# Dividing the attention contexts by their sums on VectorE instead of GpSimd in an attention and expert layer

## The chip, the cores and the metric

The kernel runs on one core of a Trainium2 chip. The metric is the device time of one execution in microseconds (us). Engines are named as the profile names them: PE is TensorE (PEld its weight loads), DVE is VectorE, ACT is ScalarE, POOL is GpSimd, SP is SyncE, which here only issues transfers.

## The reference

For each of B=4 sequences of S=2048 tokens and D=256 features, a 16-head causal attention and then two experts out of eight, each with a layer norm before and after it and with a residual:

```python
x = x + _layernorm(attn(_layernorm(x), wq, bq, wk, bk, wv, bv, wo, bo))
x = x + _layernorm(ffn(_layernorm(x), Wr, br, W1, b1, W2, b2))
# attn: out = softmax(causal(q k^T) * SCALE) v, then out @ wo + bo   (16 heads of 16)
# ffn:  scores0 = x[:, 0, :] @ Wr + br; two best experts per sequence, chosen by token 0
#       h = gelu(x @ W1g + b1g); o = h @ W2g + b2g; mean over the two experts
```

## The kernel before

There are three stages. Stage A makes q, k and v. Stage B takes the scores, exponentiates them and sums the values; for each head it leaves an undivided context and the sum of the exponentials in DRAM (`out_sums`), and the inverses of the sums in `inverse_sums`. Stage C, the only one touched, begins at about 1694 us of the trace, and works on 16 chunks of 512 tokens, n = 4b + c (sequence b, chunk c of four). For one chunk it does, in this order of need:

- **Load and divide.** The contexts go to `c_cc` and the inverses, spread over the 16 rows of each head, to `c_inv` (both 128 x 1024 float32 per chunk, four buffers, one per c). The division is one product of the two, in place in `c_cc`.
- **project** (PE, L1515): 16 matmuls `c_psA<-wo,c_cc`. There is one `c_psA`, free again when `take_projection` has read it (`a_read`). For c = 3 PE also waits for the choice of experts (`idx_done`).
- **take_projection** (DVE, L1331, then the statistics L81 to L93), a root on ACT, **add_attention** (DVE: L102, L105, L1343, statistics of `c_x`), a root on ACT, **normalise_x1** (DVE, `c_y`).
- **turn_y** (PE, L1524, transposes), copied by ACT to `c_yT`. For the first chunk of a sequence **score_experts** (PE) and **route** (DVE, L1357 to L1375) choose the experts; SP then loads their weights.
- **hidden** (PE, L1545, 16 matmuls in four groups of four, two `c_psH` buffers), **gelu** (ACT, L1462, one per group), **outer** (PE, L1558, 32 matmuls into `c_psO`).
- **experts_end** (DVE: L1390 `c_ffn<-c_psO` and statistics; for c = 0 first L1382 and L1384), a root on ACT, **experts_out** (DVE, L1406), and the store.

Each engine runs its own program, one list of calls per step (b, c), where `ahead(b, c, k)` is the chunk k places ahead. Steps (-1, 0) to (-1, 3) fill the pipeline and are called the head here. In the head PE runs project of chunk c, then turn_y and score_experts if there are any. From step (0, 0) on it runs hidden(n), outer(n), turn_y(n+2), project(n+4). ACT's list is gelu(n), root_attn(n+3), root_x1(n+3), copy_y(n+2), root_ffn(n). Nothing reorders these lists: a call that waits holds up everything behind it on its engine. POOL's list, before the change, is: load chunk n+4 once project(n) has freed its buffer, wait for the load, divide. The first four chunks are loaded by SP at the end of stage B, and POOL divides them one after the other.

Of the kernel before, what the change touches and what calls it, by code (L numbers as in the profile page):

```python
# [15 lines left out]
ALU = mybir.AluOpType  # L16
# [10 lines left out]
NC = S // CH  # L27
# [1127 lines left out]
def stage_c(nc, ins, consts, chunks, out):  # L1155


    with ExitStack() as ctx:
# [6 lines left out]
        def sem(name):  # L1165
            return ctx.enter_context(nc.semaphore(name))

        ident, wo, wr, place = consts.ident, consts.wo, consts.wr, consts.place
        x_sb, cc, inv, x_ld, cc_ld = chunks.x_sb, chunks.cc, chunks.inv, chunks.x_ld, chunks.cc_ld
# [29 lines left out]
        cc_done = sem("c_cc_done")  # L1199
# [13 lines left out]
        stood = sem("c_stood")  # L1213
# [20 lines left out]
        def ahead(b, c, k):  # L1234

            b, c = b + (c + k) // NC, (c + k) % NC
            n = b * NC + c
            return None if isinstance(n, int) and not 0 <= n < B * NC else (b, c, n)

        def steps(eng, step):  # L1240

            for c in range(NC):
                step(-1, c)
            for b in range(B):
                for c in range(NC):
                    step(b, c)

        def to_route(b, c):


            if isinstance(b, int) and b == -1:
                return 0 if c == NC - 2 else None
            return b + 1 if c == NC - 1 and not (isinstance(b, int) and b == B - 1) else None

        @block.sync
        def _(sp):
            def load_experts(b):

                sp.wait_ge(idx_done, b + 1)
                sp.sem_inc(stood, 1)  # L1260
                e = [sp.value_load(chosen[0:1, i:i + 1], min_val=0, max_val=E - 1) for i in range(2)]
                if b > 1:
                    sp.wait_ge(gelu_done, (b - 1) * NC * 2 * KD + 2)
                for i in range(2):
                    sp.dma_start(w1e[:, b % 2, i], ins["w1"][bass.ds(e[i], 1)].rearrange("a (k p) n -> p (a k) n", p=P)
                                 ).then_inc(w1_ld, 16)
                    with nc.allow_non_contiguous_dma(reason="256 words of bias"):
                        sp.dma_start(b1e[:, b % 2, i], ins["b1"][bass.ds(e[i], 1)].rearrange("a (k p) -> p (a k)", p=P)
                                     ).then_inc(w1_ld, 16)
                if b > 1:  # L1270
                    sp.wait_ge(o_read, (b - 1) * NC + 1)
                for i in range(2):
                    sp.dma_start(w2e[:, b % 2, i], ins["w2"][bass.ds(e[i], 1)].rearrange("a (k p) n -> p (a k) n", p=P)
                                 ).then_inc(w2_ld, 16)
                    sp.dma_start(b2e[:, b % 2, i], ins["b2"][bass.ds(e[i], 1)].rearrange("a d -> (a d)")
                                 .partition_broadcast(P)).then_inc(w2_ld, 16)

            def step(b, c):
                new = ahead(b, c, 4)
                if isinstance(b, int) and b == -1 and c == 1:  # L1280
                    chunks.store_inverses(sp, NPAIR - 1)
                if new and not (isinstance(b, int) and new[2] < 2):

                    sp.wait_ge(x1_done, new[2] - 1)
                    chunks.load_x(sp, new[2], new[1] % 2)
                if to_route(b, c) is not None:
                    load_experts(to_route(b, c))
                if ahead(b, c, 0):
                    n = b * NC + c
                    if n < LAST:  # L1290
                        sp.wait_ge(out_done, n + 1)
                        sp.dma_start(out_t[n], out_sb[:, c % 2]).then_inc(stored[c % 2], 16)
                    else:
                        for h, t in enumerate(HALVES):
                            sp.wait_ge(out_done, n + 1 + h)
                            sp.dma_start(out_t[n, :, t], out_sb[:, c % 2, t]).then_inc(stored[c % 2], 16)

            chunks.load_sums(sp, NPAIR - 1)
            steps(sp, step)
            for p in range(2):  # L1300
                sp.wait_ge(stored[p], 16 + 16 * (B * NC // 2 + p))

        @block.gpsimd
        def _(pool):
            def step(b, c):
                new = ahead(b, c, 4)
                if new:
                    b, c, n = new
                    if not (isinstance(n, int) and n < NC):

                        pool.wait_ge(a_done, n + 1 - NC)
                        if c == 0:
                            pool.wait_ge(chunks.inv_stored, 16 * NPAIR)
                        pool.sem_inc(stood, 1)
                        chunks.load_ctx(pool, b, c, cc_ld[c])
                    if isinstance(n, int) and n < NC:
                        pool.wait_ge(chunks.first_ld, NC * 16 * chunks.LOADS)
                    else:
                        pool.wait_ge(cc_ld[c], b * 16 * chunks.LOADS)
                    pool.sem_inc(stood, 1)  # L1320
                    nc.gpsimd.tensor_tensor(cc[:, c], cc[:, c], inv[:, c], ALU.mult
                                            ).then_inc(cc_done, 1)

            steps(pool, step)

        @block.vector
        def _(v):
            def take_projection(b, c, n):

                v.wait_ge(a_done, n + 1)  # L1330
                nc.vector.tensor_tensor(attn[:, :, :], psA[:, :, :],  # L1331
                                        consts.bo[:, :].unsqueeze(1).to_broadcast([P, TT, D]), ALU.add
                                        ).then_inc(a_read, 1)
                v.wait_ge(a_read, n + 1)
                ln_a.variance(Chain(v, chain_a, n * LN_MARKS), attn, var_a)
# [17 lines left out]
            def route(b):  # L1353

                chain = Chain(v, chain_r, b * 9)
                v.wait_ge(logits, b + 1)
                chain.mark(nc.vector.tensor_tensor(rt[:, 0], psA[0:1, 0, 0:E], consts.br[:, :], ALU.add))  # L1357
                for i in range(2):
                    score, equal, where = rt[:, 3 * i], rt[:, 3 * i + 1], rt[:, 3 * i + 2]
                    top, at = best[:, 2 * i:2 * i + 1], best[:, 2 * i + 1:2 * i + 2]  # L1360
                    chain.wait()
                    chain.mark(nc.vector.tensor_reduce(top, score, AX.X, ALU.max))
                    chain.wait()

                    chain.mark(nc.vector.scalar_tensor_tensor(out=where, in0=score, scalar=top, in1=place[:, :],
                                                              op0=ALU.is_equal, op1=ALU.mult))
                    chain.wait()
                    chain.mark(nc.vector.tensor_reduce(at, where, AX.X, ALU.min))
                    chain.wait()
                    if i == 0:  # L1370

                        chain.mark(nc.vector.tensor_scalar(equal, place[:, :], at, -3.0e38, ALU.is_equal, ALU.mult))
                        chain.wait()
                        chain.mark(nc.vector.tensor_tensor(rt[:, 3], score, equal, ALU.add))
                nc.vector.tensor_scalar(chosen[:, :], best[:, :].rearrange("o (i two) -> o i two", two=2)[:, :, 1],  # L1375
                                        float(E), None, ALU.add).then_inc(idx_done, 1)
# [49 lines left out]
            def step(b, c):  # L1426
                first = isinstance(b, int) and b == -1
                if first and c == 1:
                    chunks.invert_sums(v, NPAIR - 1)
                for k, part in ((2, normalise_x1), (1, route), (3, add_attention), (0, experts_end),  # L1430
                                (4, take_projection), (0, experts_out), (2, route)):
                    which = ahead(b, c, k)
                    if part is route:
                        if to_route(b, c) is not None and (k == 2) == first:
                            route(to_route(b, c))
                    elif which and part in (experts_end, experts_out) and which[2] == LAST:
                        if part is experts_end:
                            last_end()
                    elif which:
                        part(*which)  # L1440
# [182 lines left out]
```

## Time and profile before

| what | value |
|---|---|
| median of 3 runs | 2036.96 us (2034.55 to 2037.1) |
| the profiled execution | 2038.79 us, its span 2037.1 us |
| PE busy | 1979.3 us, 97% of the span |
| DVE busy | 1792.7 us, 88% |
| ACT busy | 1361.8 us, 67% |
| POOL busy | 304.9 us, 15% |
| chain that ended last | PE 82%, DVE 11%, ACT 3% |

The rows come from one profiled execution. Its time is 1.7 us longer than its span, for what lies around the span. A stretch in which PE is idle, or runs at its lower clock, costs time if nothing later takes it up. The busy shares are averages over three stages, so stage C has to be read by itself.

### The profile page before, as it was taken

The page shows a single profiled execution, that of the slowest core. Times are in us where ns is not written, and L with a number is a line of the kernel's source. Part 1 is how long each engine was busy: PE and PEld are TensorE (multiplying, and loading weights), DVE is VectorE, ACT ScalarE, POOL GpSimd, SP SyncE. Part 2 cuts the span into 40 slices and gives each one's busy share as a digit, 9 for nine tenths or more (in the row PEclk, how much of TensorE's full clock was granted, in tenths as well). Part 3 has the DMA queues.
Part 4 walks back from the last instruction along what each step waited for, and adds up shares of the span by engine and source line. Part 5 has one row for each costly group of instructions (what it writes and reads, how often), then busy time and mean ns, then how long its engine had stood idle before and what let it go on. Part 6 is the DMA issues. An engine that isn't in the chain of part 4 may idle for free.

```text
span 2037.1 us, 39744 instructions
## 1 busy us (share of the span) xinstructions
PE 1979.3 (97%) x15772; PEld 871.6 (43%) x15772; DVE 1792.7 (88%) x3573; ACT 1361.8 (67%) x1652; POOL 304.9 (15%) x373
## 2 busy tenths in 40 slices
PE   9999999999999999999999999999999996999997
PEld 6555333333333333333333333333333323676665
DVE  6876989999999999999999999999999935899984
ACT  5766757777777777777777777777777782333332
POOL 4333101011111101011111101010111103322000
PEclk9999989999999999999999999999999998999999
DMA  5877506050514224040514224050413023554221
GB/s 166 252 239 205 115 6 126 13 91 8 90 28 77 53 44 90 9 90 7 92 27 75 59 40 80 17 91 8 90 29 76 12 67 107 140 141 124 88 78 42
DMA packets 144923, 162.44 MB, mean 80 GB/s; under 512 B 52962, under 2 KB 118626, under 8 KB 144738
## 3 DMA queue, kind: packets, MB, share of 16 engines
q1 hardware_dynamic: 137570, 147.26, 31.3%
q0 software_dynamic: 7168, 12.64, 2.7%
q8 instruction: 124, 2.03, 0.4%
q14 instruction: 61, 0.50, 0.1%
HBM read 99.77 MB, written 59.77 MB: 78 GB/s over the span
## 4 chain that ended last, share of the span: by engine, by line
PE 82%; DVE 11%; ACT 3%; issue 1%; SPq 1%; DMA 1%; POOL 0%; ACTq 0%; POOLq 0%; DVEq 0%
PE b_psO L1121 25%; PE b_psS L1104 25%; PE b_ring L615 13%; PE a_psQK L906 6%; DVE b_pmax L631 4%; PE c_psH L1545 3%; PE a_psV L918 3%; PE c_psO L1558 2%; ACT b_prob L1068 2%; PE b_ring L613 1%; PE c_psA L1515 1%; DVE c_ln_x_stats L81 1%; PE a_psT L881 1%; DVE c_x L1343 1%; DMA c_inv<-inverse_sums 1%
## 5 line engine op out<-in xcount | busy, mean ns | idle before, releaser
L631 DVE TENSOR_REDUCE b_pmax<-b_ring 128x1 f32<-128x512 f32 (+4 forms) x2284 | 1337.1, 648 | 78.5 <-PE b_ring L615 62.4
L1068 ACT ACTIVATE b_prob<-b_psS 128x1024 f32<-128x1024 f32 (+3 forms) x1280 | 1085.1, 895 | 371.3 <-PE b_psS L1104 366.7
L1104 PE MATMUL b_psS<-g_qT,g_kT 64*128 64x512 bf16 (+6 forms) x5120 | 835.3, 348 | 10.2 <-ACT b_prob L1068 7.2
L615 PE MATMUL b_ring<-g_kT,g_qT 64*128 64x512 bf16 (+2 forms) x2500 | 716.9, 349 | 2.9 <-DVE b_pmax L631 1.5
L1121 PE MATMUL b_psO<-b_prob,g_v 128*32 128x512 f32 (+3 forms) x5120 | 596.3, 541 | 0.2
L1104 PEld LDWEIGHTS b_psS<-g_qT,g_kT 64*128 64x128 bf16 (+1 forms) x5120 | 296.0, 94 | 461.0 <-ACT b_prob L1068 342.9
L1039 POOL TENSOR_SCALAR_AFFINE_SELECT b_prob<-b_prob 128x512 f32<-128x512 f32 x256 | 163.1, 637 | 1319.4 <-ACT b_prob L1068 1319.1
L615 PEld LDWEIGHTS b_ring<-g_kT,g_qT 64*128 64x128 bf16 x2500 | 221.7, 94 | 234.6 <-DVE b_pmax L631 163.1
L613 PE MATMUL b_ring<-later,query_of 64*128 64x128 bf16 x988 | 192.6, 220 | 2.8 <-DVE b_pmax L631 2.4
L1121 PEld LDWEIGHTS b_psO<-b_prob,g_v 128*32 128x32 f32 x5120 | 103.6, 108 | 173.4 <-issue 132.7
L1545 PE MATMUL c_psH<-c_yT,c_w1e 128*128 128x512 f32 x256 | 116.7, 604 | 9.4 <-ACT c_hT L1462 7.3
L906 PE MATMUL a_psQK<-c_cc,a_w 128*128 128x512 f32 x256 | 115.8, 599 | 1.2 <-ACT c_cc L833 1.2
L1558 PE MATMUL c_psO<-c_w2e,c_hT 128*128 128x256 f32 x512 | 113.5, 380 | 0.8 <-DMA c_b2e<-in_L_ffn_b 0.8
L613 PEld LDWEIGHTS b_ring<-later,query_of 64*128 64x128 bf16 x988 | 88.3, 94 | 51.1 <-DVE b_pmax L631 24.5
L1558 PEld LDWEIGHTS c_psO<-c_w2e,c_hT 128*128 128x128 f32 x512 | 96.9, 190 | 19.9 <-issue 5.7
L1515 PE MATMUL c_psA<-wo,c_cc 128*128 128x256 f32 x256 | 66.0, 417 | 12.3 <-DVE c_attn L1331 7.0
L1545 PEld LDWEIGHTS c_psH<-c_yT,c_w1e 128*128 128x128 f32 x256 | 48.0, 192 | 68.6 <-issue 48.9
L1462 ACT ACTIVATE c_hT<-c_psH,c_b1e 128x512 f32<-128x512 f32 x64 | 43.1, 686 | 50.9 <-PE c_psH L1545 50.8
L96 ACT ACTIVATE c_ln_x_std<-c_ln_x_var,eps 128x4 f32<-128x4 f32 x16 | 4.8, 297 | 103.7 <-DVE c_ln_x_var L93 103.7
L906 PEld LDWEIGHTS a_psQK<-c_cc,a_w 128*128 128x128 f32 x256 | 47.2, 190 | 54.6 <-issue 54.0
L1515 PEld LDWEIGHTS c_psA<-wo,c_cc 128*128 128x128 f32 x256 | 53.0, 212 | 21.6 <-issue 11.8
L918 PE MATMUL a_psV<-a_w,c_cc 128*128 128x256 f32 x256 | 58.7, 382 | 0.0
(131 smaller groups left out, 1062.3 us busy)
## 6 DMA issues: line engine op xcount, KB each, us to landing
qk_parts<-a_parts SPq DMA_DIRECT2D x64, 384.0 KB, 4.4
g_qT<-qk_parts SPq DMA_DIRECT2D x184, 128.0 KB, 3.8
g_kT<-qk_parts SPq DMA_DIRECT2D x184, 128.0 KB, 5.1
out_sums<-b_outT SPq DMA_DIRECT2D x64, 256.0 KB, 2.5
v_ones<-a_v SPq DMA_DIRECT2D x16, 544.0 KB, 5.9
g_v<-v_ones SPq DMA_DIRECT2D x32, 272.0 KB, 5.7
a_x<-in_L_attn_x SPq DMA_DIRECT2D x16, 512.0 KB, 5.0
c_x<-in_L_attn_x SPq DMA_DIRECT2D x16, 512.0 KB, 5.2
```

The costliest lines, as they stand in the source:

```text
L613: self.nc.tensor.matmul(to[:, w - P:w], consts.query_of[half:half + HALF, :], consts.later[half:half + HALF, :], start=True, stop=False, s ...
L615: ins_ = self.nc.tensor.matmul(to, groups.qT[own, g, h // 2, 0, t * P:(t + 1) * P], groups.kT[own, g, h // 2, 0, pc * CH:pc * CH + w], sta ...
L631: self.nc.vector.tensor_reduce(pmax[:, c % 2].rearrange("p (h t) n -> p h t n", t=TT)[:, heads[0]:heads[-1] + 1:2, qt, pc], bank[:, 0:k * ...
L906: ins_ = nc.tensor.matmul(psQK[:, i % 2], w[:, t, k, m * P:(m + 1) * P], xT[:, n % 2, k], start=(k == 0), stop=(k == KD - 1))
L918: ins_ = nc.tensor.matmul(psV[:, t], xT[:, n % 2, k, t * P:(t + 1) * P], w[:, 2, k], start=(k == 0), stop=(k == KD - 1))
L1039: nc.gpsimd.affine_select(out=tile, in_=tile, compare_op=ALU.is_ge, fill=0.0, base=0, pattern=[[0, HG], [1, P]], channel_multiplier=-1).th ...
L1068: nc.scalar.activation(prob[:, j % PBUF, 2 * s:2 * s + 2, off:CH], psS[:, 2 * s:2 * s + 2, off:CH], ACT.Exp).then_inc(exp_done, 1)
L1104: ins_ = nc.tensor.matmul(psS[:, 2 * s + p, off:CH], kT[own, g, s, ab, kt * P:(kt + 1) * P], qT[own, g, s, ab, c * CH + off:(c + 1) * CH], ...
L1121: ins_ = nc.tensor.matmul(psO[h * VW:(h + 1) * VW, off:CH], vS[:, g, kt, h * VC:h * VC + VW], prob[:, j % PBUF, h, off:CH], start=(kt == 0 ...
L1515: ins_ = nc.tensor.matmul(psA[:, t], cc[:, c, k, t * P:(t + 1) * P], wo[:, k], start=(k == 0), stop=(k == KD - 1))
L1545: ins_ = nc.tensor.matmul(psH[:, i % 2], w1e[:, b % 2, e, k, m * P:(m + 1) * P], yT[:, k, c], start=(k == 0), stop=(k == KD - 1))
L1558: ins_ = nc.tensor.matmul(psO[:, t], hT[:, e, m, t * P:(t + 1) * P], w2e[:, b % 2, e, m], start=(i == 0), stop=(i == 2 * KD - 1))
```

## The change

The division leaves POOL's list and becomes a call on DVE. The call `divide(b, c, n)` stands in DVE's list behind `add_attention` and ahead of `experts_end` and `take_projection`. POOL keeps the loads of the chunks from the fifth on.

```diff
@@ block.gpsimd, step
                         chunks.load_ctx(pool, b, c, cc_ld[c])
-                    if isinstance(n, int) and n < NC:
-                        pool.wait_ge(chunks.first_ld, NC * 16 * chunks.LOADS)
-                    else:
-                        pool.wait_ge(cc_ld[c], b * 16 * chunks.LOADS)
-                    pool.sem_inc(stood, 1)
-                    nc.gpsimd.tensor_tensor(cc[:, c], cc[:, c], inv[:, c], ALU.mult
-                                            ).then_inc(cc_done, 1)
@@ block.vector
+            def divide(b, c, n):
+
+                if n < NC:
+                    v.wait_ge(chunks.first_ld, NC * 16 * chunks.LOADS)
+                else:
+                    v.wait_ge(cc_ld[c], b * 16 * chunks.LOADS)
+                nc.vector.tensor_tensor(cc[:, c], cc[:, c], inv[:, c], ALU.mult).then_inc(cc_done, 1)
@@ block.vector, step
-                for k, part in ((2, normalise_x1), (1, route), (3, add_attention), (0, experts_end),
+                for k, part in ((2, normalise_x1), (1, route), (3, add_attention), (4, divide), (0, experts_end),
                                 (4, take_projection), (0, experts_out), (2, route)):
```

The lists of instructions show where the products go. First, POOL at the start of stage C, before the change: all four products of the first sequence stand together, ahead of every load.

```order
L1590 UNCONDITIONAL_BRANCH
L1303 UNCONDITIONAL_BRANCH
L1321 TENSOR_TENSOR c_cc<-c_cc,c_inv 128x1024 x4
L237 DMA c_cc<-out_sums 128x1x512
L238 DMA c_inv<-inverse_sums 128x1x512
```

DVE in the head before the change, from the end of add_attention of chunk 0 (the statistics of `c_x`) to take_projection of chunk 1:

```order
L84 TENSOR_TENSOR c_ln_x_tmp<-c_ln_x_stats 128x4
L85 TENSOR_TENSOR c_ln_x_tmp<-c_ln_x_stats 128x4
L86 TENSOR_TENSOR c_ln_x_tmp<-c_ln_x_stats 128x4
L89 SCALAR_TENSOR_TENSOR c_ln_x_tmp<-c_ln_x_tmp 128x4
L91 TENSOR_SCALAR c_ln_x_mean<-c_ln_x_tmp 128x4
L93 TENSOR_TENSOR c_ln_x_var<-c_ln_x_tmp 128x4
L1331 TENSOR_TENSOR c_attn<-c_psA,bo 128x1024
L81 BN_STATS c_ln_a_stats<-c_attn 128x6 x4
```

The same place with the change (line numbers from here on are one higher):

```order
L84 TENSOR_TENSOR c_ln_x_tmp<-c_ln_x_stats 128x4
L85 TENSOR_TENSOR c_ln_x_tmp<-c_ln_x_stats 128x4
L86 TENSOR_TENSOR c_ln_x_tmp<-c_ln_x_stats 128x4
L89 SCALAR_TENSOR_TENSOR c_ln_x_tmp<-c_ln_x_tmp 128x4
L91 TENSOR_SCALAR c_ln_x_mean<-c_ln_x_tmp 128x4
L93 TENSOR_TENSOR c_ln_x_var<-c_ln_x_tmp 128x4
L1327 TENSOR_TENSOR c_cc<-c_cc,c_inv 128x1024
L1332 TENSOR_TENSOR c_attn<-c_psA,bo 128x1024
L81 BN_STATS c_ln_a_stats<-c_attn 128x6 x4
```

The product of chunk 1 now stands behind all of add_attention of chunk 0, and directly ahead of the take_projection that reads what PE makes of it. In step (0, 0), with the change, the product of chunk 4 stands between add_attention of chunk 3 and experts_end of chunk 0:

```order
L93 TENSOR_TENSOR c_ln_x_var<-c_ln_x_tmp 128x4
L1327 TENSOR_TENSOR c_cc<-c_cc,c_inv 128x1024
L1383 TENSOR_SCALAR c_b2half<-c_b2e 128x256
L1385 SCALAR_TENSOR_TENSOR c_b2mean<-c_b2e,c_b2half 128x256
L1391 SCALAR_TENSOR_TENSOR c_ffn<-c_psO,c_b2mean 128x1024
L81 BN_STATS c_ln_f_stats<-c_ffn 128x6 x4
```

Here take_projection follows only after experts_end, and before the change the row of L1327 is missing.

## Rows read from the trace of the kernel before

**Rows 1.** Two stretches: length, busy PE, PEld, DVE, ACT, POOL, PE clock, DMA.

```profile
1690.00:1739.00 49.00, 28.43 (x129) 20.99 (x125) 33.59 (x105) 5.98 (x12) 23.04 (x21) 0.79 0.39 98
1739.00:2037.00 298.00, 279.98 (x1084) 193.54 (x1084) 248.43 (x741) 108.83 (x153) 45.40 (x46) 0.99 0.37 101
```

**Rows 2.** Timeline of PE in the head: start, duration, what, idle before and releaser.

```profile
1698.29 6.62 PE L1515 MATMUL c_psA<-wo,c_cc 128*128 128x256 f32 x16 [1.35 <-POOL c_cc L1321]
1706.39 3.69 PE L1515 MATMUL c_psA<-wo,c_cc 128*128 128x256 f32 x16 [1.48 <-DVE c_attn L1331]
1715.64 6.47 PE L1515 MATMUL c_psA<-wo,c_cc 128*128 128x256 f32 x16 [5.55 <-DVE c_attn L1331]
...
1730.64 5.80 PE L1515 MATMUL c_psA<-wo,c_cc 128*128 128x256 f32 x16 [3.95 <-DVE c_chosen L1375]
...
1738.99 1.55 PE L1545 MATMUL c_psH<-c_yT,c_w1e 128*128 128x512 f32 x3 [1.67 <-DMA c_b1e<-in_L_ffn_b]
```

**Rows 3.** Timeline of DVE and POOL in the head.

```profile
1695.89 9.25 POOL L1321 TENSOR_TENSOR c_cc<-c_cc,c_inv 128x1024 f32<-128x1024 f32 x4 [3.01 <-DMA c_inv<-inverse_sums]
1696.97 0.42 DVE L1450 TENSOR_TENSOR bo<-c_psO,bo 128x256 f32<-128x256 f32 x1 [1.28 <-PE c_psO L1505]
1705.02 1.23 DVE L1331 TENSOR_TENSOR c_attn<-c_psA,bo 128x1024 f32<-128x1024 f32 x1 [7.63 <-PE c_psA L1515]
1709.45 1.38 DVE L105 TENSOR_SCALAR c_attn<-c_attn,c_ln_a_mean,c_ln_a_rstd 128x256 f32<-128x256 f32 x4
1714.27 1.22 DVE L1331 TENSOR_TENSOR c_attn<-c_psA,bo 128x1024 f32<-128x1024 f32 x1
1725.08 1.22 DVE L1331 TENSOR_TENSOR c_attn<-c_psA,bo 128x1024 f32<-128x1024 f32 x1
1739.05 1.22 DVE L1331 TENSOR_TENSOR c_attn<-c_psA,bo 128x1024 f32<-128x1024 f32 x1
```

**Rows 4.** Groups by line in stage C: count, busy, mean ns, idle before.

```profile
L1321 POOL TENSOR_TENSOR c_cc<-c_cc,c_inv 128x1024 f32<-128x1024 f32 x16 | 37.7, 2364 | 76.1 <-DMA c_inv<-inverse_sums 76.1
L1343 DVE TENSOR_TENSOR c_x<-c_x,c_attn 128x1024 f32<-128x1024 f32 x16 | 19.6, 1225 | 0.6
```

**Rows 5.** DVE work beside POOL's products: the first and the last.

```profile
1723.50 0.95 DVE L84 TENSOR_TENSOR c_ln_x_tmp<-c_ln_x_stats 128x4 f32<-128x4 f32 x1
...
1898.57 3.53 DVE L105 TENSOR_SCALAR c_y<-c_x,c_ln_x_mean,c_ln_x_rstd 128x256 f32<-128x256 f32 x4
```

**Rows 6.** Timeline of PE from hidden(2) on: selected starts.

```profile
1777.98 7.08 PE L1545 MATMUL c_psH<-c_yT,c_w1e 128*128 128x512 f32 x16
...
1928.47 7.03 PE L1545 MATMUL c_psH<-c_yT,c_w1e 128*128 128x512 f32 x16
...
1946.57 7.03 PE L1545 MATMUL c_psH<-c_yT,c_w1e 128*128 128x512 f32 x16
...
1965.05 3.60 PE L1545 MATMUL c_psH<-c_yT,c_w1e 128*128 128x512 f32 x8
...
1980.36 3.60 PE L1545 MATMUL c_psH<-c_yT,c_w1e 128*128 128x512 f32 x8
```

**Rows 7.** Chain that ended last, one project: start, duration.

```profile
1943.28 3.46 PE c_psA L1515 x16
```

**Rows 8.** Timeline of DVE, start of add_attention in chunks 10 and 11.

```profile
1937.87 0.18 DVE L102 RECIPROCAL c_ln_a_rstd<-c_ln_a_std 128x4 f32<-128x4 f32 x1 [1.44 <-ACT c_ln_a_std L96]
...
1956.38 0.16 DVE L102 RECIPROCAL c_ln_a_rstd<-c_ln_a_std 128x4 f32<-128x4 f32 x1
```

**Rows 9.** Timeline of ACT: root_ffn(10) and the first gelu of chunk 11.

```profile
1946.43 0.30 ACT L96 ACTIVATE c_ln_f_std<-c_ln_f_var,eps 128x4 f32<-128x4 f32 x1 [2.10 <-DVE c_ln_f_var L93]
...
1948.49 0.69 ACT L1462 ACTIVATE c_hT<-c_psH,c_b1e 128x512 f32<-128x512 f32 x1 [0.46 <-PE c_psH L1545]
```

**Rows 10.** Waits of stage C: engine and line, awaited, total us, times, longest.

```profile
PE c_psO L1558 <- DMA c_b2e<-in_L_ffn_b: 0.8, 1, 0.8
PE c_psH L1545 <- ACT c_hT L1462: 7.3, 8, 2.8
```

## The prediction

> **What bounds the kernel now.** I read the page first: PE is busy nearly throughout, but its slices dip where stage C begins. So I took the windows next, cut at the first hidden matmul. Behind it PE is busy 280 of 298 us at clock 0.99, while DVE has 248 us of work [rows 1]. The 49 us ahead of it are another regime: PE 28 us at clock 0.79, DVE 34 us. Neither is full; the two take turns. The timeline of PE shows it: project(1) and project(2) were released by DVE's reading of `c_psA`, after 1.48 and 5.55 us of idling, project(3) by the choice of experts, and hidden(0) by a weight load [rows 2]. Only project(0) waited for POOL; its other products were done by 1705.1 in one run of 9.25 us [rows 3], while DVE and PE were still on chunk 0. In the head the products of chunks 1 to 3 are thus off the path.
>
> **The product itself.** POOL takes 2.36 us. DVE has not done this one, but `c_x<-c_x,c_attn` has the same shape, type and two SBUF inputs: 1.225 us [rows 4]. I take 1.25 with the gap to the next instruction. 16 of them add 20 us to DVE.
>
> **What leaves with POOL's products.** DVE instructions that began inside one were held until it ended: four L105 that take 1.38 undisturbed [rows 3] took 3.53, a 128x4 operation 0.95 [rows 5] where the 128x4 operations of [rows 8] take 0.16 to 0.18. I count 12 such holds, from 0.3 to 2.2 us, the first and last of them in [rows 5], 19.3 us together. By busy time alone the change is a wash for DVE. Where the products stand decides.
>
> **The head, step by step.** DVE's list in step (-1, c) is add_attention(c-1), divide(c), take_projection(c), and PE's project(c) lies between the last two. PE can no longer project chunk c while DVE is in add_attention(c-1).
>
> - *Chunk 0.* DVE ends L1450 at 1697.39 [rows 3], divides until 1698.7, and project(0) starts at 1698.73 instead of 1698.29 [rows 2]: +0.4.
> - *Chunk 1.* take_projection(1) began at 1714.27 because add_attention(0) had just ended [rows 3]. Now that is 1714.7, divide(1) lasts to 1715.95, project(1) follows. PE has then idled 10 us. After 3.95 and 5.55 us of idling a project took 5.80 and 6.47 at the lower clock, after 1.48 us 3.69 at the full one [rows 2]. I take 6.6, as for project(0). With 0.1 of signalling, take_projection(1) starts at 1722.65: +8.4.
> - *Chunk 2.* From take_projection(1) to (2) DVE worked without a break for 10.81 us [rows 3], 0.8 of it a hold [rows 5]: 10.0 is left, so add_attention(1) ends at 1732.7. divide(2) takes it to 1733.9, project(2) after 11 us of idling to 1740.6: +15.5.
> - *Chunk 3.* From take_projection(2) to (3) it was 13.97 us [rows 3], route included, 2.1 of it a hold of the kind in [rows 5]: 11.9 is left, to 1752.5. divide(3) takes it to 1753.8. From project(3) to hidden(0) it was 8.35 us, of which 1.67 were the wait for weights [rows 2]; that wait is gone, as route is done some 5.4 us behind 1740.6, and the weights came 8.4 us behind route. So 6.7, and 0.8 more for the slower clock: hidden(0) starts at 1761.3 instead of 1738.99 [rows 2]: **+22.3**.
>
> That is three times 1.25 + 6.7 put in series, less what overlapped or waited anyway.
>
> **The start of the steady part.** outer(0) waited 0.8 us for its weights [rows 10], which now land long before; with what trails it I give back 1.0. divide(4) of step (0, 0) replaces holds of its own size there. **-1.0.**
>
> **The steady part.** A chunk takes PE 18.10 us undisturbed, and 18.48 with score_experts [rows 6]. Count from the start of a hidden. add_attention starts at 9.40 [rows 8], root_ffn at 17.96 [rows 9], 8.56 later. The next gelu could start 1.6 us after that, at 19.57; it waited 0.46 for PE instead [rows 9]. PE needs the buffer which that gelu frees for the third group of the next hidden, at 18.10 + 3.44 = 21.54, half of its 16 matmuls. With a product in the chain the gelu runs from 20.82 to 21.51. It just fits: no stall, no slack. DVE idled 1.44 us at L102 there [rows 8], more than the 1.25 that it gets.
>
> Behind a chunk with route it does not fit. There add_attention started at 9.81 [rows 8]. The product of the chunk before delays take_projection from 0.2 to 1.1, so now it is 10.7; + 8.56 + 1.25 is root_ffn at 20.5, the gelu ends at 22.8, and PE wanted it at 21.9: 1.0 us late with the edges. The next chunk has the mean of the biases (0.8 us) in its chain and comes 0.9 late, the one after is on time. Three such places, the last without the second step, since no project is left: 3 x 1.0 + 2 x 0.9 + 0.1 for rounding = 4.9.
>
> Before, hidden(2) to hidden(13) took 202.38 us [rows 6]. Undisturbed that is 11 x 18.10 + 3 x 0.38 less one project of 3.46 [rows 7]: 196.8. So 5.6 us were lost, mostly where a hold fell into the same chain. 4.9 against 5.6: **-0.7.** After the last product all moves rigidly.
>
> **Sum.** 22.3 - 1.0 - 0.7 = +20.6 us. Against its own span: 2037.1 to 2057.7, its own time 2038.8 to 2059.4. That execution lies 1.8 above the median of the runs, so I predict for a median 2036.96 + 20.6 = **2057.5**.
>
> The clock is the softest term. A project at the lower clock cost 5.80 to 6.62 [rows 2], so I could be 0.8 too high three times, 2.4 in all, or some 0.5 too low. After the longer idling it might also stay low into hidden(0): +2.
> The Trainium skill (TensorE: Matmul & The Clock Gate, What's actually happening) has the array at 1.2 GHz after idling and at 2.4 GHz once busy, and nothing between. By it a fully slow project would cost twice the 3.46, 6.9 instead of 6.6, and the sum would be 21.5.
>
> **Rivals.**
>
> 1. *By busy time, the product is paid by the holds* (chance 0.03). Then 20.0 is added, 19.3 comes back, and the time stays within a microsecond: 2037 to 2038. For it speaks the sum; against it, that a hold costs only where DVE is on the path, while three products of the head go straight onto it. The Trainium skill (SBUF — State Buffer, Who interferes with whom) says that VectorE with two SBUF inputs, and GpSimd, hold the shared ports one at a time, the later one blocked whole; the trace agrees: 3.53 for 1.38.
> 2. *Faster* (0.02): division c is taken ahead of add_attention(c-1), or PE's idling in the head is made up later. From that point the head costs 0.4 and only the returns count; if also each steady wait for a gelu went, that is up to 7.3 us [rows 10]: 2030 to 2035. DVE's list has the call behind add_attention, and behind the head PE is busy 94% [rows 1], so it can make up little.
> 3. *DVE becomes the bound behind the head too* (0.08): the chain passes 21.54 at every chunk. Each 0.3 us more in it costs 0.3 on 12 chunks, 3.6 in all; if nothing of the product is hidden, 12 x 1.25 = 15: 2061 to 2073. Against it: the 0.46 us that ACT waited and the 1.44 that DVE waited [rows 8, 9].
> 4. *The head costs less* (0.07): the projects run faster than I think, or hidden(0) was late for another reason. With three projects at the full 3.69 it is 9 less: 2046 to 2053.
>
> **Numbers.** The forecast, serial head and an even steady part, has 0.80; its own range is 2054 to 2060.5. The range over all takes in most of rivals 4 and the near part of 3: 2050 to 2063. About 0.2%, 4 us, can be told from no change here. Slower by more than that: forecast and rivals 3 and 4, 0.95. Same 0.03, faster 0.02.
>
> **What the profile would show.** Right: 16 products on DVE of 1.2 us; three gaps on PE ahead of projects 1 to 3 of 10 to 11 us, released by DVE; projects of 6 to 6.9 us; hidden(0) about 22 us after where it was, and hidden(13) about 20.5; no L105 group over 1.5 us; PE's waits for gelus about 1 us at chunks 4, 8 and 12. Wrong: a head shift well under 18 (step *chunk 1* or the clock), or a distance of hidden(2) to hidden(13) off 201.7 by more than 2 (the steady chain).

## The result, and the profile after the change

| | before | with the change |
|---|---|---|
| median | 2037.03 us (4 runs, 2034.55 to 2042.4) | 2061.34 us (4 runs, 2058.96 to 2066.52) |
| ratio | 1 | 1.0119, 95% interval 1.009 to 1.0149 |
| span of the profiled execution | 2037.1 us | 2061.5 us |

The change makes the kernel 24.3 us slower, by the interval 18 to 30; 20.6 were forecast. The total lies in the range, but not each step held: two terms were forecast with the wrong sign, and that the sum still came near was in part luck.

To find the parts I cut the traces at four matmuls of PE: the start of the bias matmul (`c_psO<-c_wob`, the first PE work of stage C), hidden(0), hidden(2) and hidden(13). Here is PE's timeline with the change, to be read beside [rows 2] and [rows 6].

```profile
1693.10 1.16 PE L1506 MATMUL c_psO<-c_wob,ones 128*128 128x256 f32 x4 [2.47 <-DVE c_wob L1448]
1696.04 6.08 PE L1516 MATMUL c_psA<-wo,c_cc 128*128 128x256 f32 x16 [1.77 <-DVE c_cc L1327]
1712.68 6.29 PE L1516 MATMUL c_psA<-wo,c_cc 128*128 128x256 f32 x16 [10.56 <-DVE c_cc L1327]
1730.22 6.05 PE L1516 MATMUL c_psA<-wo,c_cc 128*128 128x256 f32 x16 [11.25 <-DVE c_cc L1327]
...
1749.47 6.66 PE L1516 MATMUL c_psA<-wo,c_cc 128*128 128x256 f32 x16 [10.97 <-DVE c_cc L1327]
...
1756.84 3.60 PE L1546 MATMUL c_psH<-c_yT,c_w1e 128*128 128x512 f32 x8
...
1796.05 7.03 PE L1546 MATMUL c_psH<-c_yT,c_w1e 128*128 128x512 f32 x16
...
1809.83 1.04 PE L1525 MATMUL c_psT<-ident,c_y 128*128 128x128 f32 x8
1811.76 3.72 PE L1516 MATMUL c_psA<-wo,c_cc 128*128 128x256 f32 x16 [0.90 <-DVE c_cc L1327]
1815.32 7.03 PE L1546 MATMUL c_psH<-c_yT,c_w1e 128*128 128x512 f32 x16
...
2006.53 3.60 PE L1546 MATMUL c_psH<-c_yT,c_w1e 128*128 128x512 f32 x8
2012.98 3.70 PE L1546 MATMUL c_psH<-c_yT,c_w1e 128*128 128x512 f32 x8 [2.85 <-ACT c_hT L1463]
```

In the head projects 1 to 3 now wait 10.6 to 11.3 us for their products on DVE and then take 6.05 to 6.66 us. The granted clock in these three stretches is 0.58, 0.61 and 0.55 of full speed, where 1.0 is 2.4 GHz and 0.5 is 1.2 GHz; in projects of 3.6 to 3.7 us it is 1.00. In the steady part PE stands for 0.90 us between the transposes and project, in every chunk. The start of stage C before the change, and a matmul group near the end of that trace:

```profile
1695.83 1.10 PE L1505 MATMUL c_psO<-c_wob,ones 128*128 128x256 f32 x4 [2.47 <-DVE c_wob L1447]
...
1986.80 5.40 PE L1545 MATMUL c_psH<-c_yT,c_w1e 128*128 128x512 f32 x8 [2.84 <-ACT c_hT L1462]
```

| stretch | before | with the change | difference | forecast |
|---|---|---|---|---|
| bias matmul to hidden(0) | 43.16 | 63.74 | +20.6 | +22.3 |
| hidden(0) to hidden(2) | 38.99 | 39.21 | +0.2 | -1.0 |
| hidden(2) to hidden(13) | 202.38 | 210.48 | +8.1 | -0.7 |
| hidden(13) to the end | 56.74 | 54.97 | -1.8 | 0 |
| stage C's start (bias matmul) | 1695.83 | 1693.10 | -2.7 | 0 |

I do not put the last two lines down to the change. Stage C began anywhere from 1689 to 1696 us in the traces of this study, though all of these kernels have the same stages A and B. And behind the same wait of 2.84 us the next eight matmuls took 5.40 us before the change and 3.70 with it. For this last stretch the traces of this study fall into two sets, 55.0 to 55.1 and 56.4 to 57.9 us, and the kernels do not sort them. So totals scatter by several us, and the stretches inside stage C are the better measure.

DVE's rows behind hidden(2) (start 1796.05) with the change, to set beside [rows 8]:

```profile
1805.45 0.18 DVE L102 RECIPROCAL c_ln_a_rstd<-c_ln_a_std 128x4 f32<-128x4 f32 x1 [1.44 <-ACT c_ln_a_std L96]
...
1810.49 1.22 DVE L1327 TENSOR_TENSOR c_cc<-c_cc,c_inv 128x1024 f32<-128x1024 f32 x1
1811.62 1.22 DVE L1391 SCALAR_TENSOR_TENSOR c_ffn<-c_psO,c_b2mean 128x1024 f32<-128x1024 f32 x1
```

The first row starts add_attention, 9.40 us behind hidden(2). The product starts 5.04 us later, and project starts when it ends. DVE itself had waited 1.44 us for a root just before add_attention: it is not full, its product stands on the wrong side of that wait. By groups, the price and the lack of holds:

```profile
L1516 PE MATMUL c_psA<-wo,c_cc 128*128 128x256 f32 x256 | 69.7, 433 | 45.4 <-DVE c_cc L1327 45.4
L105 DVE TENSOR_SCALAR c_y<-c_x,c_ln_x_mean,c_ln_x_rstd 128x256 f32<-128x256 f32 x64 | 22.1, 409 | 0.6
L1327 DVE TENSOR_TENSOR c_cc<-c_cc,c_inv 128x1024 f32<-128x1024 f32 x16 | 19.5, 1219 | 0.0
```

The product costs 1.219 us on DVE, as its like in [rows 4] said. L105 on `c_y` has a mean of 409 ns; before it was 537:

```profile
L105 DVE TENSOR_SCALAR c_y<-c_x,c_ln_x_mean,c_ln_x_rstd 128x256 f32<-128x256 f32 x64 | 30.4, 537 | 0.6
```

The holds are gone: DVE's busy time in stage C is the same within a microsecond (from 1690 us on, 282.0 before and 281.6 with the change), and yet the kernel is slower.

### The profile page after: what moved, and what is told of

It is laid out like the page before. It is cut to its first block and busy times, and to the rows that moved or that the text cites. A ratio compares the mean times of both kernels' runs of the same rounds, so it can differ in the third digit from the quotient of the medians.

```text
span 2061.5 us, 39728 instructions
## 1 busy us (share of the span) xinstructions
PE 1978.7 (96%) x15772; PEld 872.0 (42%) x15772; DVE 1790.8 (87%) x3589; ACT 1363.2 (66%) x1652; POOL 265.9 (13%) x357
```

## The experiments

Two theories stand against each other from here on. Place: a product costs what its position in DVE's list makes PE wait, nothing else. Amount: a product on DVE costs its share wherever it stands. The results of the first four runs are in one table behind them. The diffs show the deciding lines of each edit.

**The head alone.** `cc_rest` is a second semaphore, so that PE can tell the two sources apart.

```diff
-                pe.wait_ge(cc_done, n + 1)
+                if n < NC:
+                    pe.wait_ge(cc_done, n + 1)
+                else:
+                    pe.wait_ge(cc_rest, n + 1 - NC)
@@ block.gpsimd, step
+                    if n >= NC:
+                        pool.wait_ge(cc_ld[c], b * 16 * chunks.LOADS)
+                        pool.sem_inc(stood, 1)
+                        nc.gpsimd.tensor_tensor(cc[:, c], cc[:, c], inv[:, c], ALU.mult).then_inc(cc_rest, 1)
@@ block.vector, step
-                    elif which:
+                    elif which and not (part is divide and which[2] >= NC):
```

> The four products of the head stay on DVE where the change put them, the twelve others go back to POOL. Theory A (place): the head pays for itself, hidden(0) about 20.6 us later than before as in the changed kernel, and hidden(2) to hidden(13) back at about 202.4 us: 2056 to 2058. Theory B (amount: every product on DVE costs its share, wherever it stands): 4 of 16 products cost 4/16 of 24 us, so 2043.

**The rest alone.** The same edit mirrored: POOL takes the products with `n < NC`, DVE those from the fifth on.

> The four products of the head go back to POOL, the twelve others stay on DVE behind add_attention. Theory A: the head as before, or 0.8 us less for the hold that is gone; project(n+4) waits 0.9 us for its product in each chunk from 4 on, period 19.27 us, hidden(2) to hidden(13) about 210.5 us as in the changed kernel: 2043 to 2045. Theory B: 12/16 of 24 us, so 2055. The rival by which a product behind add_attention delays only the gelu chain, as I predicted: 202 us for that stretch and 2036.

**The product ahead of add_attention**, the whole edit:

```diff
-                for k, part in ((2, normalise_x1), (1, route), (3, add_attention), (4, divide), (0, experts_end),
+                for k, part in ((2, normalise_x1), (1, route), (4, divide), (3, add_attention), (0, experts_end),
```

> All sixteen products on DVE, but each ahead of add_attention instead of behind it. Theory A: in the steady part the product falls into the 1.2 to 1.4 us in which DVE waits for the root, project does not wait, period 18.1 us, only the 0.8 us of a table load behind each first chunk of a sequence is left, hidden(2) to hidden(13) about 199 us. In the head project(c) runs beside add_attention(c-1): hidden(0) about 7 us later than before instead of 20.6. Together 2037 to 2041. Theory B (amount): unchanged against the changed kernel, 2061.

**And the head's four at once**, on top of that:

```diff
             v.wait_ge(o_read, 1)
+            for c in range(NC):
+                divide(0, c, c)
             steps(v, step)
@@ block.vector, step
-                    elif which:
+                    elif which and not (part is divide and which[2] < NC):
```

> All sixteen products on DVE: the four of the head in one run at the start, while DVE waits for project(0), the others ahead of add_attention. Theory A: head as before (between -1 and +0.5 us), steady part as in divide_first (about 199 us instead of 202.4), no DVE instruction held: 2031 to 2034, faster than both kernels. Theory B (amount): 2061.

| kernel | to hidden(0) | (0) to (2) | (2) to (13) | median us | ratio, 95% interval |
|---|---|---|---|---|---|
| before | 43.2 | 39.0 | 202.4 | 2035.82 | 1 |
| with the change | 63.7 | 39.2 | 210.5 | 2061.34 | 1.0119 (1.009 to 1.0149) |
| head_on_dve | 64.9 | 36.9 | 203.1 | 2053.36 | 1.0085 (1.006 to 1.0111) |
| rest_on_dve | 42.4 | 39.3 | 210.5 | 2042.56 | 1.0028 (1.0016 to 1.0041) |
| divide_first | 47.4 | 36.9 | 198.8 | 2031.26 | 0.9974 (0.9962 to 0.9987) |
| four_first | 41.3 | 37.0 | 198.8 | 2025.78 | 0.9959 (0.9945 to 0.9974) |

All four went by place. The median of the kernel before is that of its runs beside the last four. The head's loss is whole with only the head's four products on DVE, and the steady loss whole with only the other twelve; the two add up. The total of head_on_dve came out 2.6 us under its forecast, 2056 to 2058; its head is even 1.2 us longer than with the change, but it gets 2.1 us back up to hidden(2), and stage C began at 1690.4 in its trace. rest_on_dve came 0.4 us under its forecast, 2043 to 2045, with these rows:

```profile
1749.20 3.72 PE L1524 MATMUL c_psA<-wo,c_cc 128*128 128x256 f32 x16 [0.90 <-DVE c_cc L1332]
1752.76 7.03 PE L1554 MATMUL c_psH<-c_yT,c_w1e 128*128 128x512 f32 x16
...
1768.47 3.72 PE L1524 MATMUL c_psA<-wo,c_cc 128*128 128x256 f32 x16 [0.90 <-DVE c_cc L1332]
1772.03 7.03 PE L1554 MATMUL c_psH<-c_yT,c_w1e 128*128 128x512 f32 x16
```

The period is 19.27 us and the 0.90 is there without any change to the head. In divide_first and four_first it is gone. The same place in divide_first:

```profile
1773.15 1.04 PE L1525 MATMUL c_psT<-ident,c_y 128*128 128x128 f32 x8
1774.02 3.62 PE L1516 MATMUL c_psA<-wo,c_cc 128*128 128x256 f32 x16
1777.48 7.03 PE L1546 MATMUL c_psH<-c_yT,c_w1e 128*128 128x512 f32 x16
...
1795.58 7.03 PE L1546 MATMUL c_psH<-c_yT,c_w1e 128*128 128x512 f32 x16
```

The period is 18.10 us, 1.17 less than with the change. Ten projects lie between hidden(2) and hidden(13), and ten times 1.17 is the whole difference: same sixteen products, same engine, 11.7 us less in the steady part. Both kernels are faster than the kernel before, by 0.3% and 0.4%. Both were better than forecast. divide_first (2037 to 2041 were forecast) has a head 4.2 us longer where I had counted 7, and gets 2.1 us back up to hidden(2), which I had not counted. four_first came 5.2 us under its range of 2031 to 2034: its head is 1.9 us shorter where at most 1 was forecast, and 2.0 us more come back up to hidden(2). The stretches account for 7.5 of its 10.0 us; the rest lies outside them. From four_first, DVE:

```profile
1691.49 4.63 DVE L1327 TENSOR_TENSOR c_cc<-c_cc,c_inv 128x1024 f32<-128x1024 f32 x4
1698.19 1.23 DVE L1332 TENSOR_TENSOR c_attn<-c_psA,bo 128x1024 f32<-128x1024 f32 x1 [2.06 <-PE c_psA L1518]
```

```profile
1773.77 0.17 DVE L102 RECIPROCAL c_ln_x_rstd<-c_ln_x_std 128x4 f32<-128x4 f32 x1
1775.27 1.22 DVE L1327 TENSOR_TENSOR c_cc<-c_cc,c_inv 128x1024 f32<-128x1024 f32 x1
1776.79 0.18 DVE L102 RECIPROCAL c_ln_a_rstd<-c_ln_a_std 128x4 f32<-128x4 f32 x1 [0.30 <-ACT c_ln_a_std L96]
```

The first four lie in DVE's wait for project(0), of which 2.06 us are still left. In the steady part the wait for the root is 0.30 us instead of 1.44: the product fills it.

**One call later.** If the chain in front of the product sets the time, lengthening it by experts_end must show.

```diff
-                for k, part in ((2, normalise_x1), (1, route), (3, add_attention), (4, divide), (0, experts_end),
+                for k, part in ((2, normalise_x1), (1, route), (3, add_attention), (0, experts_end), (4, divide),
```

> The changed kernel with each product one call later, behind experts_end. Theory A (project waits for a product at the end of the chain gelu, root, add_attention): experts_end adds 3.5 us to that chain, the period goes from 19.27 to about 22.8 us, hidden(2) to hidden(13) from 210.5 to about 245, the whole to about 2103; PE's wait for the product is 4.4 us in each chunk instead of 0.9. Theory B (amount): 2061 as the changed kernel.

Measured: median 2129.30 us, ratio 1.0469 (1.0442 to 1.0495), hidden(2) to hidden(13) 267.1 us, period 24.35 us in the chunk shown.

```profile
1793.48 1.04 PE L1525 MATMUL c_psT<-ident,c_y 128*128 128x128 f32 x8
1798.81 5.41 PE L1516 MATMUL c_psA<-wo,c_cc 128*128 128x256 f32 x16 [4.29 <-DVE c_cc L1327]
1804.06 7.03 PE L1546 MATMUL c_psH<-c_yT,c_w1e 128*128 128x512 f32 x16
```

The wait is what was forecast, 4.3 us (5.1 in three chunks). The stretch came out 22 us longer than the forecast 245, for a reason that I had counted in the head and forgotten here: behind such a wait project is slower, here 5.41 us at a granted clock of 0.68 instead of 3.72 at 1.00. The ten projects between hidden(2) and hidden(13) took 5.1 to 6.7 us each, 21 us more in all than at 3.72. Every chunk pays both.

**What of not dividing at all?** four_first without any product; PE waits for the loads themselves, and the contexts stay undivided.

```diff
-                pe.wait_ge(cc_done, n + 1)
+                if n < NC:
+                    pe.wait_ge(chunks.first_ld, NC * 16 * chunks.LOADS)
+                else:
+                    pe.wait_ge(cc_ld[c], b * 16 * chunks.LOADS)
```

> The division is left out everywhere (PE waits for the loads themselves); the contexts stay undivided. Against four_first it shows what sixteen products on DVE still cost in their best places: if they lie in DVE's waits, 1 us or less in the steady part (198.8 from hidden(2) to hidden(13)) and 1.2 in the head. If the amount of work on DVE counts, up to 12 x 1.22 = 15 us less.

Measured: 2023.42 us, ratio 0.9957 (0.9939 to 0.9974); hidden(2) to hidden(13) 198.79 us against 198.80. In these places twelve products of 1.22 us on DVE cost nothing in the steady part. Up to hidden(0) it takes 37.1 us instead of 41.3, more than the 1.2 forecast: project(0) also ran right behind the bias matmul, in 3.68 us instead of 5.38. In the ratio to the kernel before, which ran beside each, the two kernels are alike, 0.9957 and 0.9959.

**Do the holds cost?** The kernel before, with more work for POOL behind each of the last twelve products:

```diff
+                    if n >= NC:
+                        for i in range(2):
+                            wait_for(pool, spare_done, 2 * (n - NC) + i)
+                            nc.gpsimd.tensor_tensor(spare[:, :, :], consts.wo[:, :, :], consts.wo[:, :, :], ALU.mult
+                                                    ).then_inc(spare_done, 1)
```

> The kernel before, with two products of 128 x 512 on POOL (about 1.2 us each) behind each of the last twelve divisions, written to a tile that nobody reads. If POOL's products cost time by holding DVE's instructions, the holds grow by up to 2.4 us per chunk and hidden(2) to hidden(13) goes from 202.4 to between 208 and 220 us, the whole to 2042 to 2055. If the holds lie in DVE's free time, 202.4 and 2036.

Measured: 2050.26 us beside 2032.46 for the kernel before, ratio 1.0084 (1.0063 to 1.0105). hidden(2) to hidden(13) took 214.7 us instead of 202.4, so 2.2 us of POOL's time more per chunk cost 1.1. No project behind the head waits for POOL in this trace, so it is not that the products came too late. POOL and DVE:

```profile
1787.49 2.76 POOL L1323 TENSOR_TENSOR c_cc<-c_cc,c_inv 128x1024 f32<-128x1024 f32 x1 [5.81 <-DMA c_inv<-inverse_sums]
1790.21 2.21 POOL L1328 TENSOR_TENSOR c_spare<-wo 128x512 f32<-128x512 f32 x2
```

```profile
1788.16 4.73 DVE L105 TENSOR_SCALAR c_y<-c_x,c_ln_x_mean,c_ln_x_rstd 128x256 f32<-128x256 f32 x4
```

Four instructions that take 1.38 us undisturbed end at 1792.9, half a microsecond behind POOL's last. Here the holds reach PE: its waits for a gelu are 19.2 us in 12 places here, against 7.3 in 8 [rows 10].

**The clock in the head.** The changed kernel with matmuls that only fill PE's gaps; `WARM` is (0, 38, 42, 42), and in the second (0, 20, 22, 22).

```diff
+            def keep_busy(count):
+                for i in range(count):
+                    nc.tensor.matmul(psH[:, i % 2, 0:D], consts.ones[:, :], wob[:, 0], start=True, stop=True)
+
             def project(b, c, n):
+                if 0 < n < NC:
+                    pe.wait_ge(a_read, n)
+                    keep_busy(WARM[n])
```

> The changed kernel with 38, 42 and 42 matmuls more on PE ahead of projects 1 to 3, which write a part of c_psH that nobody reads; they only fill the 10 to 11 us in which PE waits for DVE. If the lower clock is a part of the head's price, projects 1 to 3 take 3.6 us instead of 6.0 to 6.7 and hidden(0) comes about 8 us earlier: 2051 to 2054 against the changed kernel's 2061. If the price is the series of waits alone, the projects end no earlier and the time stays at 2061 or more.

The first missed, at 2080.01 us (ratio 1.0236, 1.0212 to 1.0261), by my sizing: each of these matmuls is two rows in the trace, and 84 rows took 18.4 us where the gap was 11. The projects did run in 3.62 us, but late. The second is the test:

> pe_kept_busy again with 20, 22 and 22 filling matmuls instead of 38, 42 and 42: each is two passes of 0.216 us, which the first size had not counted, so that they now end before the product does (8.6 to 9.5 us in gaps of about 9 to 10). If the clock is part of the head's price, projects 1 to 3 take 3.5 us instead of 6.0 to 6.7, and from the bias matmul to hidden(0) it is about 56 us instead of 63.7: 2052 to 2055. If not, 63.7 and 2061.

```profile
1701.01 8.90 PE L1512 MATMUL c_psH<-c_wob,ones 128*128 128x256 f32 x40 [1.32 <-DVE c_attn L1333]
1710.24 3.72 PE L1524 MATMUL c_psA<-wo,c_cc 128*128 128x256 f32 x16 [0.33 <-DVE c_cc L1328]
```

Projects 1 to 3 take 3.72 us each. Bias matmul to hidden(0): 55.9 us instead of 63.7. Median 2055.82, ratio 1.0109 (1.0083 to 1.0135); 2052 to 2055 was forecast. So of the changed kernel's 63.7 us in the head the lower clock costs 7.8. That is not 7.8 of the 20.6 that the change added, since three of the four projects before the change ran slowly too, in 5.80 to 6.62 us [rows 2].

**Both at once.** four_first with filling matmuls in its head, in two sizes. The first has 6 ahead of the bias matmul, then 7, 5, 24 and 17 ahead of projects 0 to 3.

> The kernel four_first with such filling matmuls ahead of projects 0 to 3. Projects 0, 2 and 3 at the full clock are 2 us shorter each; the first two come ahead of the choice of experts, whose weights hidden(0) waits for, so hidden(0) comes 3 to 4.5 us earlier: from the bias matmul about 37.5 us instead of 41.3, and the whole 3 to 4.5 us under four_first. Rival: hidden(0) is set by the weights from elsewhere, no gain.

> four_first_busy again with half as many filling matmuls (3 at the start, then 3, 3, 12 and 8). Projects 0 and 2 at the full clock end about 2 us earlier each, so the experts are chosen 3 to 4 us earlier and hidden(0) comes about 37.5 us behind the bias matmul instead of 41.3: 3 to 4 us under four_first. If hidden(0) is set by something else, no gain.

The first gave 2024.29 us (ratio 0.9957, 0.9942 to 0.9972), the head 40.9 us in its trace, which is of the slowest of its five executions, 2029.7; the second 2029.85 (0.9976, 0.9961 to 0.9992), the head 43.7. Neither had the forecast gain over four_first. In the first all four projects took 3.62 us and the weights were not waited for, but the filling matmuls ahead of project(3) ran on for 4.1 us after the experts had been chosen, and hidden(0) followed project(3). In the second hidden(0) waited for the weights:

```profile
1725.77 1.04 PE L1534 MATMUL c_psT<-ident,c_y 128*128 128x128 f32 x8
1733.38 9.60 PE L1555 MATMUL c_psH<-c_yT,c_w1e 128*128 128x512 f32 x16 [6.58 <-DMA c_b1e<-in_L_ffn_b]
```

The experts were chosen 2.5 us earlier behind the bias matmul than in four_first (31.0 instead of 33.5), but their weights then took longer, and behind that wait hidden(0) took 9.60 us at a granted clock of 0.78, where undisturbed it is 7.0 to 7.1 at 1.00. Landing times between 1700 and 1741 us, first in four_first, then here:

```profile
c_w1e<-in_L_ffn_W SPq DMA_DIRECT2D x2, 256.0 KB, 3.7
...
c_b1e<-in_L_ffn_b SPq DMA_DIRECT2D x2, 1.0 KB, 4.1
```

```profile
c_w1e<-in_L_ffn_W SPq DMA_DIRECT2D x2, 256.0 KB, 9.2
...
c_b1e<-in_L_ffn_b SPq DMA_DIRECT2D x2, 1.0 KB, 9.2
```

The 1 KB load takes 9.2 us as well, so it is not its size. POOL's loads of the next chunks are under way in the same stretch, but they are in four_first and not_divided too, where the 1 KB loads landed in 4.1 and 3.4 us. What differs is that POOL's loads themselves landed more slowly here, 13.0 us against 9.3 in four_first for `c_cc`. Why the transfers were slow in this one trace stays open; no kernel takes POOL's loads away.

## Why the prediction was right and where it was wrong

- **The product itself:** right. 1.25 was taken, 1.22 it is.
- **The head, step by step:** the mechanism as described, the size 1.7 us too high. Counted from the bias matmul, take_projection(1) came 7.5 us later (forecast 8.4), take_projection(2) 14.0 (15.5), hidden(0) 20.6 (22.3). These are the two rows of DVE from which the first two are counted:

```profile
1719.01 1.22 DVE L1332 TENSOR_TENSOR c_attn<-c_psA,bo 128x1024 f32<-128x1024 f32 x1 [6.38 <-PE c_psA L1516]
...
1736.31 1.22 DVE L1332 TENSOR_TENSOR c_attn<-c_psA,bo 128x1024 f32<-128x1024 f32 x1 [6.15 <-PE c_psA L1516]
```

  The term that was mis-sized is the project at the lower clock: 6.08, 6.29, 6.05 and 6.66 us where I took 6.6, which is 1.3 of the 1.7. pe_kept_busy_2 shows that the clock is there to be paid at all, 7.8 us for three projects. The mean granted clock in the four was 0.60, 0.58, 0.61 and 0.55. The Trainium skill (TensorE: Matmul & The Clock Gate, What's actually happening) has two levels for that clock, 1.2 and 2.4 GHz, and none between. By it a project fully at the lower level would take 6.9 us, an estimate from twice the 3.46; none reached it, and the means between 0.5 and 1 agree that each ran in part at either level.
- **The start of the steady part, -1.0:** wrong by 1.2 and in sign. The return was undersized: where the products are not in the way, in head_on_dve and divide_first, the stretch is 2.1 us shorter than before, not 1.0. But project(4) and project(5) each waited 0.90 us for their product, which this step left out; at 1.17 each that is 2.3, and 2.3 less 2.1 is the +0.2.
- **The steady part, -0.7:** wrong, it is +8.1. The step that failed is "With a product in the chain the gelu runs from 20.82 to 21.51. It just fits: no stall, no slack." I followed the product into the chain to the gelu and forgot its own reader. add_attention starts at 9.40 and takes 5.0 us, so the product ends at 15.7; PE is done with hidden, outer and the transposes at 18.10 - 3.46 = 14.6 and wants to project. In the trace project starts at 15.71 behind hidden (1796.05 to 1811.76). The period is 1.17 us longer, 19.27 against 18.10, 0.90 of it shown as idle, and ten projects make 11.7. With it all of hidden comes later, so the gelu that I feared for waits for PE again, and the returns from the holds (some 3.6 us in divide_first: 198.8 against 202.4) are swallowed. rest_on_dve shows the 8.1 alone, divide_first takes it away with one swap, divide_last makes it 64.8. The prediction had named this as its own sign of being wrong: a distance off 201.7 by more than 2, and it is 210.5. Of the PE waits for gelus that it expected behind chunks with route, about 1 us each, 0.4 each was left.
- **The sum** was near in part by luck, because two errors met execution noise: +1.7 too much in the head, 10.0 too little behind it, and 4.5 us by which the traced pair differs outside the change. Within stage C up to hidden(13) the change costs 28.9 us in the traces, not 20.6; the interval of the medians, 18 to 30 us, holds both that and the 24.3.
- **The rivals.** The first, by busy time, described DVE's busy time rightly, but its 2037 to 2038 us did not come. For the holds in it: the Trainium skill (SBUF — State Buffer, Who interferes with whom) has the shared ports of VectorE and GpSimd as a lock, by which the engine that issues second is blocked whole. pool_doubled agrees, where 1.38 us became 4.73. The prediction put this down to two SBUF inputs. That fits its 0.95 us row, L84; the instructions of its 3.53 us and of the 4.73 here are L105, a tensor_scalar with one tensor input, which the same section counts among those that can take both ports. The third, DVE as the bound at every chunk, gave the right direction and a range that holds the result, 2061 to 2073, by the wrong reader: DVE was never full, PE's wait was for `c_cc` and not for a gelu. The fourth fell. The second needed another order of calls: with it divide_first gave 2031.3 us, within the 2030 to 2035 named, though its head cost 4.2 us and not 0.4, and four_first 2025.8, below it.

## What to carry to other kernels

When work moves to another engine, its place in that engine's list can matter more than its length (here the same sixteen products on DVE gave medians of 2026, 2031, 2061 and 2129 us): ask for each item moved who reads it next and when that reader is free, and only then what stands behind it. A wait of that engine for someone else is a free slot, if the item stands ahead of the wait; on the far side of it the same item is on the path. Before an idle matmul engine is costed at the length of its wait, the slower matmuls behind the wait have to be added.

## What was not expected of the hardware

- A wait of 2.84 us of PE near the end left the next eight matmuls at 5.40 us, at a granted clock of 0.68, in the trace of the kernel before, and at 3.70 us and 1.00 with the change, where the same instructions stand around it. Of the thirteen traces five show 3.70, seven 5.1 to 5.4, one 6.69, behind the same 2.84 to 2.85 us of wait. It is worth 1.7 us of the total.
- PE's project after waits of 4.3 us took 5.3 to 6.7 us in divide_last, five times 5.41; after waits of 10 to 11 us 6.0 to 6.7, after 0.90 us 3.72.
- A 1 KB load took 4.1 us to land in one kernel and 9.2 in another that asked for it 2.5 us earlier in its stage.
